# A perceiver layer on one core: the key copies in two parts, one transfer for the row maxima, and the P*V product of tile 9 behind the last scores

**Profile.** How to read it: one execution, slowest core, us unless ns; L and a number is a source line. 1 busy time by engine, 2 the same in 40 slices (tenths; PEclk the granted TensorE clock), 3 DMA queues, 4 the chain that set the end, 5 groups by cost and what they waited for, 6 DMA issues and landing times. The chain is left out here.

```text
span 718.6 us, 17181 instructions
## 1 busy us (share of the span) xinstructions
PE 660.1 (92%) x6569; PEld 512.7 (71%) x6569; DVE 413.8 (58%) x1492; ACT 399.0 (56%) x539; POOL 234.8 (33%) x209
## 2 busy tenths in 40 slices
PE   8776999999999999999999999999887877999997
PEld 4545677777767767677786777767755565899987
DVE  4863766667666676756767567676418366321212
ACT  2462675665756657566665665656552573535250
POOL 3573334253332633336233352432016042112110
PEclk9995999999999999999999999999887898999999
DMA  8763465556565565755557555553312000011011
GB/s 164 186 153 80 112 150 126 142 127 153 140 136 142 122 148 124 162 143 115 136 130 166 142 117 131 136 115 73 87 52 62 1 1 16 1 47 43 29 44 31
DMA packets 61188, 75.22 MB, mean 105 GB/s; under 512 B 9480, under 2 KB 45568, under 8 KB 61088
## 3 DMA queue, kind: packets, MB, share of 16 engines
q1 hardware_dynamic: 59264, 72.68, 42.5%
q10 hardware_dynamic: 1824, 1.12, 0.7%
HBM read 33.59 MB, written 0.52 MB: 47 GB/s over the span
## 5 line engine op out<-in xcount | busy, mean ns | idle before, releaser
L776 DVE CUSTOM_DVE_ANT_0 masked_scores_junk<-scores_rows,mark_pass 128x512 bf16<-128x512 f32 (+1 forms) x512 | 267.2, 572 | 149.8 <-PE scores_rows L576 148.1
L430 ACT ACTIVATE probs<-wide 128x1024 f32<-128x1024 f32 (+1 forms) x208 | 210.1, 1021 | 155.2 <-PE wide L592 155.2
L576 PE MATMUL scores_rows<-key_stack,q_pass 96*128 96x512 f32 (+1 forms) x512 | 165.7, 411 | 5.5 <-DMA key_stack<-keys_lo 2.4
L592 PE MATMUL wide<-q_pass,key_stack 98*128 98x256 f32 (+1 forms) x832 | 142.5, 298 | 18.7 <-DVE keys_lo L764 9.5
L592 PEld LDWEIGHTS wide<-q_pass,key_stack 98*128 98x128 f32 (+1 forms) x832 | 118.5, 189 | 48.2 <-issue 43.2
L334 POOL TENSOR_SCALAR mark_pass<-mask_raw 128x1601 bf16<-128x1601 int32 x15 | 84.3, 5618 | 193.0 <-DMA mask_raw<-in_mask_BxSxS_if 160.7
L625 PE MATMUL out_acc<-probs,values 128*32 128x128 f32 (+1 forms) x3328 | 115.8, 278 | 0.3 <-ACT probs L430 0.3
L325 POOL TENSOR_TENSOR q_pass<-q_roles,constants 96x256 fp32r<-96x256 f32 x128 | 75.0, 613 | 100.4 <-PE wide L592 89.5
L576 PEld LDWEIGHTS scores_rows<-key_stack,q_pass 96*128 96x128 f32 x512 | 81.8, 193 | 33.3 <-DVE chunk_max L776 15.9
L625 PEld LDWEIGHTS out_acc<-probs,values 128*32 128x32 f32 (+1 forms) x3328 | 84.6, 110 | 29.2 <-issue 24.5
L1412 ACT ACTIVATE hidden<-moe_bank,b_cols 128x512 f32<-128x512 f32 x64 | 41.0, 689 | 50.0 <-PE moe_bank L1448 49.0
(11 more groups left out here) (173 smaller groups left out, 608.2 us busy)
## 6 DMA issues: line engine op xcount, KB each, us to landing
key_stack<-keys_hi SPq DMA_DIRECT2D x124, 128.0 KB, 2.4
mask_raw<-in_mask_BxSxS_if SPq DMA_DIRECT2D x32, 400.2 KB, 6.6
key_stack<-keys_hi SPq DMA_DIRECT2D x128, 72.1 KB, 2.1
context<-in_ctx SPq DMA_DIRECT2D x16, 512.0 KB, 5.0
key_stack<-keys_lo SPq DMA_DIRECT2D x64, 128.0 KB, 2.6
key_stack<-keys_lo SPq DMA_DIRECT2D x64, 72.1 KB, 2.1
context<-in_ctx SPq DMA_DIRECT2D x16, 256.0 KB
w<-in_L_ffn_w SPq DMA_DIRECT2D x16, 256.0 KB, 3.0
```

What stands on the lines that cost most here:

```text
L430: nc.scalar.activation(probs[0:r, n % 3, :], bank(use)[0:r, :], ACT.Exp).then_inc(read_of(use), 1)
L576: last = nc.tensor.matmul(s1[n % 3][:, w * i:w * i + w], q1[b % 2][0:KS, P * j:P * j + P], kst[b % 2][0:KS, j // 2, 512 * c:512 * c + w], ...
L592: last = nc.tensor.matmul(s2[0:r, 256 * g:256 * g + 256], kst[b % 2][p0:p1, g, P * t:P * t + r], q2[b % 2][p0:p1, 256 * g:256 * g + 256], ...
L776: op = nc.vector.tensor_tensor_reduce(out=sjunk[:, n % 3, at:at + w], in0=s1[n % 3][:, at:at + w], in1=a1[b % 2][:, 512 * c:512 * c + w], ...
```

**Starting point.**

| what | before |
|---|---|
| time, median of 3 runs | 722.57 us (720.89 to 723.73) |
| profiled execution: its own time / span | 720.34 us / 718.6 us |
| TensorE matmul (PE) busy | 660.1 us, 92% |
| VectorE (DVE) busy | 413.8 us, 58% |
| ScalarE (ACT) busy | 399.0 us, 56% |
| granted TensorE clock, mean | 0.967 of full speed |

**Computes.**

```python
q = heads(layernorm(x), Wq, bq); k = heads(ctx, Wk, bk); v = heads(ctx, Wv, bv)
scores = einsum('bhqd,bhkd->bhqk', q, k) / sqrt(8)
scores = where(mask > 0, scores, -10000.0)
x = x + (softmax(scores) @ v).reshape(B, 64, 128) @ Wo + bo
```

**Change tried.** The first 1024 keys of a batch are copied in two parts of 512: ScalarE starts the high copy of the first part when the first matmul has signalled (`keys_begun`), and VectorE makes the low copy part by part. The bank is still given back once, after the second low copy. One transfer brings both rows of maxima (high and low part) to the queries, instead of one each. In the last step of a batch, `pv` of tile 9 is issued after the scores of tiles 11 and 12, not ahead of `max_rows`.

```diff
+KEY_PARTS = [[(0, 512), (512, 1024)], [(1024, SK)]]
 ...
-                sp.wait_ge(khi_ready, 2 * b + half + 1)
+                sp.wait_ge(khi_ready, 3 * b + 2 + half)
 ...
-                for r in range(2):
-                    sp.dma_start(q2[b % 2][KS + r:KS + r + 1, :].rearrange("p (k c) -> p k c", c=P).bitcast(F32),
-                                 mrow[NJ * r:NJ * r + NJ, b % 2, :]).then_inc(negmax_landed, 16)
+                sp.dma_start(q2[b % 2][KS:KS + 2, :].rearrange("r (k c) -> r k c", c=P).bitcast(F32),
+                             mrow[:, b % 2, :]).then_inc(negmax_landed, 16)
 ...
             def key_hi(b, half):
                 use = ("K", b, half)
-                lo, hi = HALF[half]
-                await_filled(act, use)
-
                 if b >= 1:
                     act.wait_ge(reloc_landed[half], RELOC * b)
-                nc.scalar.activation(st_hi[:, lo:hi], bank(use)[:, 0:hi - lo], ACT.Identity, bias=bk[:, 0:1]).then_inc(khi_ready, 1)
+                for part, (lo, hi) in enumerate(KEY_PARTS[half]):
+                    if half == 0 and part == 0:
+                        act.wait_ge(keys_begun, b + 1)
+                    else:
+                        await_filled(act, use)
+                    at = lo - HALF[half][0]
+                    nc.scalar.activation(st_hi[:, lo:hi], bank(use)[:, at:at + hi - lo], ACT.Identity, bias=bk[:, 0:1]).then_inc(khi_ready, 1)
 ...
                     last = nc.tensor.matmul(bank(use)[:, a - lo:z - lo], wk[:, :], ctxT[:, a:z], start=True, stop=True)
+                    if a == 0:
+                        last.then_inc(keys_begun, 1)
 ...
                     if i > 0:
                         pv(b, 2 * i - 2)
+                    if 0 < i < 5:
                         pv(b, 2 * i - 1)
                     if i == 5 and b + 1 < B:
                         max_rows(b + 1)
 ...
                     if i == 5:
                         scores(b, NT - 1, masked)
+                        pv(b, NT - 4)
                         pv(b, NT - 3)
 ...
             def key_lo(b, half):
                 use = ("K", b, half)
-                lo, hi = HALF[half]
-                dve.wait_ge(khi_ready, 2 * b + half + 1)
-                nc.vector.scalar_tensor_tensor(out=st_lo[:, lo:hi], in0=bank(use)[:, 0:hi - lo], scalar=bk[:, 0:1],
-                                               in1=st_hi[:, lo:hi].bitcast(F32), op0=ALU.add, op1=ALU.subtract).then_inc(read_of(use), 1)
+                for part, (lo, hi) in enumerate(KEY_PARTS[half]):
+                    dve.wait_ge(khi_ready, 3 * b + 2 * half + part + 1)
+                    at = lo - HALF[half][0]
+                    op = nc.vector.scalar_tensor_tensor(out=st_lo[:, lo:hi], in0=bank(use)[:, at:at + hi - lo], scalar=bk[:, 0:1],
+                                                        in1=st_hi[:, lo:hi].bitcast(F32), op0=ALU.add, op1=ALU.subtract)
+                op.then_inc(read_of(use), 1)
```

More of the change, by code:

```diff
@@ L175, in cross_attention @@
         q2_ready = sem("q2_ready")
+        keys_begun = sem("keys_begun")
         khi_ready = sem("khi_ready")
@@ L287, in _ @@
             load_ctx(1)
-            sp.wait_ge(khi_ready, 1)
+            sp.wait_ge(khi_ready, 2)
             relocate(0, 0, 0)
@@ L464, in _ @@
             copy_ctxT(0, 1)
-            act.wait_ge(khi_ready, 1)
+            act.wait_ge(khi_ready, 2)
             for g in range(NG):
@@ L607, in scores @@
                 if t == 0:
-                    pe.wait_ge(negmax_landed, 32 * (b + 1))
+                    pe.wait_ge(negmax_landed, 16 * (b + 1))
                 await_turn(pe, ("tile", b, t))
```

**Estimate beforehand.** TensorE was taken to bound the loop over batches; -1 (split) - 2 (one transfer) + 1 (P*V move) = -2 us from 722.57 gave 720.5 us, 8 times in 10 between 716.5 and 724.5.

**Effect.** New time over old: 0.9962, so close to no change.

| what | before | after |
|---|---|---|
| time, median of 19 runs each | 721.07 us (719.13 to 725.35) | 719.02 us (716.78 to 723.78) |
| ratio, 95% interval | | 0.9962 (0.9945 to 0.998) |
| profiled execution: its own time / span | 720.34 / 718.6 us | 721.89 / 720.0 us |

A forecast was written before the change was run, and what follows sets the result against it.

The forecast's parts named there:

- -1 us for the split: Key copies of the first half in two parts: 0 to 0.1 us gained per batch, about 1 us in all.
- -2 us for the single transfer: Transfer of the row maxima: one issue saves about 0.7 us where TensorE waits for it, about 2 us in all.
- +1 us for the P*V move: P*V of tile 9, end of a batch: net -0.1 to +0.1 us per batch, put at +1 us in all.
- TensorE's waits in the loop over batches: From 120 to 520 us: 7.4 us for the low copy of the keys, 2.2 us for the row maxima.
- TensorE waits for the low copy: Key split: TensorE waits for the low copy, so a high copy some 0.5 us earlier is not what it needs.
- VectorE's scan stands before it: Ahead of the low copy VectorE is in a scan ending at 323.58; the wait for ScalarE behind is 0.22 us.
- a second fixed cost of 0.22 us: Two low copies pay the fixed cost twice, 0.22 us each beside about 1.03 ns per column, which eats the gain.
- the 0.22 us gained: VectorE's wait for ScalarE between scan and low copy, 0.22 us, which the split could save.
- 0.7 us in the three or four batches: One transfer for two saves about 0.7 us only in batches where TensorE waits for it, about 2 us in all.
- tile 11 moves up by at most 0.3 us: End of a batch: tile 11 needs the bank freed at 303.38, began at 303.69, so gains at most 0.3 us.
- a stop of about 0.25 us: With P*V of tile 9 moved, TensorE stands for about 0.25 us ahead of tile 11.
- the way to a slower time that the prediction named: Stop ahead of tile 11 not paid back, 0.25 us in 15 batches, extra fixed costs delay scans: about 727 us.

**Why the prediction was right in sum, and wrong in its parts.**

The prediction gave 720.5 us, 2 us below the kernel before; the change brought 2.05 us. The forecast sum of -1 us for the split, -2 us for the single transfer and +1 us for the P*V move had the right signs, but every term was too small by a factor of about two or more (each edit alone: 3.5 and 5.4 us faster, 2.1 us slower). The terms don't add up either: alone they make 6.7 us. That the sum came out right was luck. The main cause of the measured outcome: the split of the keys and the single transfer together make the kernel 0.93% faster (with the P*V put back ahead of the maxima, 713.75 against 722.04 us, ratio 0.9907), and the move of the P*V of tile 9 gives more than half of that back (whole change 0.9962, 0.38% faster). The move costs about 4 us by these ratios beside the other two edits, more than the 2.1 us that it costs alone. A likely reason, not tested: alone, it also removes waits for the maxima, which the single transfer removes anyway.

**Where the net gain lies.** The prediction looked for it in TensorE's waits in the loop over batches and had no term for the clock. In the traces the loop did not get shorter: batches 2 to 14 took 396.2 us after and 394.4 us before, batch 15 26.9 and 26.0 us; the stretch behind the last maxima took 21.35 and 23.35 us. Over all runs the clock differs: the mean granted clock was 0.975 of full speed after the change (19 runs) and 0.969 in 46 runs of the kernel before (those timed beside the kernels with fewer edits). Within the runs of one kernel, a mean clock lower by 0.001 goes with about 0.47 us more (a line fitted to 125 runs). By that estimate the clock is worth about 2.7 us, about as much as the whole net gain. In which stretches the runs without a trace differ is not shown, and no run held the clock fixed.

**The split.** The prediction said that TensorE waits for the low copy, that VectorE's scan stands before it, and that a second fixed cost of 0.22 us eats the 0.22 us gained. The first two hold: after the change the low copies start as the scan ends, with no wait for ScalarE. (The scan's end is 323.50 in the row, 322.81 + 0.69, and not 323.58; the wait of 0.22 us behind it was read rightly.) The third failed. Two copies took 1.41 us from the start of the first to the end of the second, against 1.28 us for one, 0.13 us more, and TensorE's stop fell from 0.58 to 0.40 us in the batch read. The 0.22 us came from the lengths of single copies; one of 512 columns takes 0.75 us, so two of them overlap by about 0.08 us. The Trainium skill, Perfetto Trace Analysis, "Optimizing Scalar/DVE Operations", gives a data-access overhead of about 125 ns per VectorE instruction on PSUM and says that the latency seen in a profile is about twice that, as half of it overlaps with the next instruction. The 0.13 and 0.22 us here agree with it. So the term of 1 us for the split was too small: alone it made the kernel 3.5 us faster (718.57 against 722.04 us, ratio 0.9948). In its trace batches 2 to 14 were 1.0 us shorter and the stretch behind the last maxima 1.1 us; where the rest lies stays open.

**The single transfer.** The prediction counted 0.7 us in the three or four batches where TensorE waits for the maxima, 2 us in all. With that edit alone the kernel took 716.68 against 722.04 us, ratio 0.9928. Two things were left out. A late batch, one in which TensorE waits for the maxima, costs more than its wait: before, the batches with waits of 0.33 and 0.43 us took 30.9 us where the usual one took 30.1 us. With one transfer none took over 30.5 us. And the last batch has no scans of a next batch to fill with; behind the waits of 0.43 and 1.48 us around its maxima TensorE's clock fell to half (1.2 of 2.4 GHz) from 517.2 to 524.0 us. The clock fell likewise about 2 us behind that wait with the split alone and with one transfer in all but the last batch; in none of the four traces with one transfer in the last batch did it fall there, before 530 us. One transfer for the last batch alone took 719.99 against 721.76 us (ratio 0.9981, interval up to 1.0001) and for all batches but the last 719.00 us (0.9962), so the last batch's share is likely, not certain. With the P*V move alone it fell earlier, at 516.6 us, behind a wait of 0.86 us for the maxima themselves and before the transfers had landed, so the transfer is not the only way into it. The two levels are those of the Trainium skill, TensorE: Matmul & The Clock Gate, "What's actually happening", which puts the lower one down to an idle engine. The falls behind waits of 1.48 to 1.50 us agree with that. From the last maxima to the last output copy it takes 20.9 to 21.4 us without the fall and 22.2 to 25.5 us with it. How long the clock stays low differed from 3.4 to 13.7 us between traces, so the price of one such fall isn't known from one trace each.

**The P*V move.** The prediction said that tile 11 moves up by at most 0.3 us, because in one batch of the trace it began at 303.69 us while the copy that frees its bank ended at 303.38 us, with a stop of about 0.25 us, and that the moved work fills small gaps. That step failed. A matmul starts about 0.3 us after the end of the copy that frees its bank (0.31 us before, 0.30 us after), so tile 11 already stood at that limit: from the start of the keys' matmuls to tile 11 it was 3.22 us with the move alone and 3.22 us without it. Taking 0.54 us of P*V from ahead of it only made an idle stop there (0.52 us in the batch read with the move alone, 0.57 us after the whole change), and the same work behind it put the next batch's first tile from 6.88 to 7.28 us (medians of 14 batches). The trace before also has a wait that the prediction did not count, 0.43 us for the maxima themselves ahead of the last batch; with the move it is 0.86 us, and batch 15 takes 26.9 us instead of 26.0 us. This is the way to a slower time that the prediction named, an unpaid stop in each batch; it happened, and the two other edits, with the clock, outweighed it. Alone the move made the kernel slower, 724.16 against 722.04 us.

**What stays open.** Batches 2 to 14 and the stretch from the last maxima to the last output copy, summed in each kernel's one trace, differ from the measured gains by up to 4 us. The first batch (30.8 to 33.3 us) and the layers behind the attention (182.5 to 185.6 us from the last copy of outputs to the end, the same code in all kernels) vary between traces by about as much. The clock has a part in that: in the first batch it stood at half for 11.5 us before the change and for 6.8 us after it, and that batch took 33.1 and 30.8 us.

**What to carry to other kernels.**

Before work is moved away from ahead of an instruction, look whether that instruction already starts at its release: the end of what frees its buffer plus the usual delay, not that end alone. If it does, the work was hidden there, and behind it the work costs much of its time again (here 0.3 to 0.4 of 0.54 us in each batch). A wait in the last, emptier round of a loop should be priced with the granted clock of the stretch behind it. The mean granted clock of all runs shows what one trace can't. And each edit of a bundle is worth a run alone, since terms of opposite sign can hide in a small sum.

**What was not expected of the hardware.**

- From the end of VectorE's copy to the start of the matmul that waited for its bank: 0.30 to 0.31 us in the three kernels read for it.
- Two issues of a 4 KB transfer on one queue take 1.38 us and one of 8 KB takes 0.67 us; TensorE's wait shrank by 0.55 us of that in the last batch (1.48 to 0.93 us).
- Behind a wait of 1.5 us in a stretch that was otherwise well filled, TensorE's clock was at half for 3.4 to 6.8 us in three traces; with the P*V move alone it fell for 13.7 us behind a wait of 0.86 us, while after the whole change, with a wait of the same 0.86 us, it did not fall.
- Within the runs of one kernel, a mean granted clock lower by 0.01 goes with about 4.7 us more (125 runs, a fitted line with a standard error of 0.3; an estimate).
